# Causal attention with queries on partitions: one score pass, turned probabilities, values made with tokens on partitions

## The chip, the cores and the metric

The kernel runs on one core of one Trainium2 chip. The metric is device time in microseconds (us), from the first to the last instruction with what lies around them.

## What is computed

The reference is one block with a modulated causal attention and two layers of local attention with a gated MLP. Only the causal attention is touched. For each of 4 batches and 16 heads, with 1024 tokens and head size 64:

```
q, k, v = einsum('bsx,xAnh->Abnsh', layernorm(x) * (1 + ca) + sa, w);  q = q + q_bias
a = q k^T / 8 + relative_causal(q emb^T / 8)          # emb: 32 sines and cosines of the distance
a = softmax(where(tril, a, -1e9));  o = a v
x = x + ga * (o @ out_kernel * OUT_C + out_bias)
```

The kernel folds the relative positions into the contraction: a head's query and key vectors are 64 projected values and 32 (in the new kernel 64) position values. Matrix products are made in two fp32r parts, a high part and the rest ("low"), of each factor: hi*hi, hi*lo and lo*hi.

## The kernel before

**Data.** HH and HL (high and low part of the normalised input, features on partitions, 8 chunks of 512 tokens) and all of X stay on chip. Weights come from DRAM scratch, one pair of heads at a time. The work is a loop of 16 iterations of two pairs (L509, L624, L723, L808, L885), so 64 heads; pairs are indexed by a group of four heads and a batch.

**One head** is 12 steps (L30): a step (c, j) takes 128 keys (tile j) on partitions against up to 512 queries (half c), cut to the queries that are not masked, so that the widths are 512, 384, 256, 128 for c = 0 and four times 512, then 512, 384, 256, 128 for c = 1: 4,608 columns. The exps come out with keys on partitions, which is how the product with v wants them, but the row maximum must be known before: it is found in a pass of its own.

- Maximum pass of the next head (`max_piece`, L556, L771): 12 pieces of hi*hi scores with queries on partitions, 4,608 columns, masks added by a bf16 matmul (L566), reduced by DVE (L773). The 8 x 128 maxima are joined (L778), turned by PE (L572), negated (L782) and sent by DMA into row 96 of qh (L501); row 96 of kh is 1, so the matmul subtracts the maximum.
- Scores (`scores`, L574): three matmuls (L581 to L583) and a bf16 mask matmul (L585) on diagonal tiles, into two banks `st`.
- ACT (`exp`, L700) takes the exp twice, as fp32 into p32 (L707) and rounded into ph (L709). The low part p32 - ph is made by DVE (L789) in 8 steps and by POOL (L849) in 4, at the steps in BY_POOL (L443).
- Outputs (`outputs`, L588): three matmuls (L597, L598, L600) into `po`; the 128 columns of v are 64 values and 64 ones, so the row sums come out beside the output. ACT copies `po` to `ou` (L714).
- Denominators: SP sends a row of `ou` to `den` (L491), DVE takes the reciprocal (L794), SP writes it to DRAM (L494) and reads it back on 64 partitions (L496), POOL multiplies (`normalise`, L867). Per pair two matmuls with `wo` (L607), which DVE adds to X (L799).

**Projections** of the next pair go through one bank g0 in ten units (PROJ, L438) at the places in PROJ_AT: 4 of q, 2 of k, 2 of v, and 2 that turn v with PE (L548). DVE scales q (L754, L756), POOL adds the two position parts (L858), ACT makes the high part (L698), POOL the low part (L864). k: L686, L761. v: L689, L691, L768.

The order on each engine is written out by hand; engines meet by semaphores and each engine runs its queue in order.

## Time and profile before

| | |
|---|---|
| time, median of 3 runs | 2583.86 us (2581.35 to 2586.1) |
| the profiled execution | 2586.31 us, span 2584.5 us |
| busy, share of the span | PE 89%, PEld 67%, DVE 78%, ACT 63%, POOL 47% |
| mean granted PE clock | 0.949 of full speed |
| attention stage | 82.76 us (first projection) to 1568.5 us (last addition) |

Busy time of PE counts each matmul from its start to its modelled end, and neighbours overlap, so 89% does not say how full the array is: the distance from start to start of two neighbours does. DVE and ACT instructions overlap likewise by about 0.1 us.

### The profile page before, as it was taken

How to read it: one execution, taken by the hardware profiler on the slowest of the kernel's cores; microseconds unless marked ns; L12 is line 12 of the kernel's file. 1: busy time of each engine (PE TensorE's matmuls, PEld its weight loads, DVE VectorE, ACT ScalarE, POOL GpSimd, SP SyncE). 2: the span in 40 equal slices, each digit the busy share in tenths (PEclk: the TensorE clock that was granted, in tenths of full speed). 3: DMA queues.
4: the chain of work that ended last, by engine and by line, in shares of the span. 5: the costliest groups of instructions: out<-in, count | busy, mean ns of one | idle time of the engine just before them, and what ended most of it. 6: DMA issues, size and time to landing. Idle time of an engine off the chain costs nothing. (4 is left out here: it accounts for less than half of the span.)

```text
span 2584.5 us, 50243 instructions
## 1 busy us (share of the span) xinstructions
PE 2298.2 (89%) x14809; PEld 1737.5 (67%) x14875; DVE 2006.8 (78%) x3295; ACT 1633.3 (63%) x3896; POOL 1213.9 (47%) x903
## 2 busy tenths in 40 slices
PE   5599999999999999999999994788888878988877
PEld 2277777777777777777777771566665456766634
DVE  4488888888888888888888885787776567787755
ACT  2266666666666666666666661688886348888832
POOL 2255555555555555555555553344443124444410
PEclk9599999999999999999999996899999889899979
DMA  4000000000000000000000002011110001011100
GB/s 158 27 19 23 19 30 23 30 23 30 23 30 22 31 22 20 29 23 30 23 30 23 30 23 90 21 26 26 26 24 20 0 13 29 21 28 24 24 5 32
DMA packets 53093, 74.18 MB, mean 29 GB/s; under 512 B 24426, under 2 KB 31516, under 8 KB 52484
## 3 DMA queue, kind: packets, MB, share of 16 engines
q1 hardware_dynamic: 53060, 73.78, 9.7%
q8 instruction: 16, 0.26, 0.0%
q14 instruction: 17, 0.14, 0.0%
HBM read 48.32 MB, written 6.55 MB: 21 GB/s over the span
## 5 line engine op out<-in xcount | busy, mean ns | idle before, releaser
L707 ACT ACTIVATE p<-st 128x512 f32<-128x512 f32 (+3 forms) x769 | 377.1, 490 | 469.5 <-PE st L585 383.1
L773 DVE TENSOR_REDUCE mxp<-sm 128x1 f32<-128x512 f32 (+3 forms) x780 | 405.0, 550 | 120.2 <-PE sm L566 98.3
L849 POOL TENSOR_TENSOR pl<-p,ph 128x512 fp32r<-128x512 f32 (+1 forms) x256 | 294.2, 1149 | 348.3 <-ACT ph L709 326.3
L789 DVE TENSOR_TENSOR pl<-p,ph 128x512 fp32r<-128x512 f32 (+3 forms) x512 | 420.6, 838 | 18.1 <-ACT ph L709 15.9
L709 ACT ACTIVATE ph<-st 128x512 fp32r<-128x512 f32 (+3 forms) x769 | 373.4, 486 | 0.0
L1361 POOL TENSOR_TENSOR pb_l<-pb_l,rs_l 128x512 f32<-128x512 f32 x128 | 158.8, 1240 | 369.1 <-DVE rs_l L1309 369.1
L597 PE MATMUL po<-ph,vh 128*128 128x512 f32 (+3 forms) x769 | 312.2, 406 | 0.0
L600 PE MATMUL po<-pl,vh 128*128 128x512 f32 (+3 forms) x769 | 273.5, 356 | 9.7 <-DVE pl L789 9.7
L864 POOL TENSOR_TENSOR ql<-qf,qh 96x512 fp32r<-96x512 f32 x132 | 183.3, 1389 | 206.0 <-ACT qh L698 206.0
L563 PE MATMUL sm<-kh,qh 96*128 96x512 f32 (+3 forms) x780 | 271.9, 399 | 1.1 <-DVE mxp L773 1.1
L581 PE MATMUL st<-qh,kh 97*128 97x512 f32 (+3 forms) x769 | 267.9, 348 | 2.9 <-DMA qh<-mrow 2.9
L582 PE MATMUL st<-ql,kh 96*128 96x512 f32 (+3 forms) x769 | 268.6, 349 | 0.0
L583 PE MATMUL st<-qh,kl 96*128 96x512 f32 (+3 forms) x769 | 266.9, 347 | 0.0
L598 PE MATMUL po<-ph,vl 128*128 128x512 f32 (+3 forms) x769 | 265.1, 345 | 0.0
L1191 ACT ACTIVATE pb_l<-s_ps_l,nm_l,r_l 128x128 f32<-128x128 f32 x512 | 226.9, 459 | 0.0
L858 POOL TENSOR_TENSOR qf<-qf,qt 32x512 f32<-32x512 f32 x132 | 180.7, 1369 | 98.1 <-DVE qf L756 83.7
L600 PEld LDWEIGHTS po<-pl,vh 128*128 128x128 f32 x769 | 145.2, 189 | 48.4 <-DVE pl L789 30.1
L598 PEld LDWEIGHTS po<-ph,vl 128*128 128x128 f32 x769 | 146.3, 190 | 32.6 <-issue 15.3
L597 PEld LDWEIGHTS po<-ph,vh 128*128 128x128 f32 x769 | 147.9, 192 | 29.4 <-issue 15.3
L871 POOL TENSOR_TENSOR ot<-ou,rb 64x1024 f32<-64x1024 f32 x65 | 155.1, 2386 | 21.8 <-POOL pl L849 11.1
L563 PEld LDWEIGHTS sm<-kh,qh 96*128 96x128 f32 x780 | 154.2, 199 | 15.6 <-DVE mxp L773 3.7
L1092 PE MATMUL s_ps_l<-kT_l,qT_l 64*64 64x128 f32 x2112 | 151.0, 284 | 14.1 <-issue 10.8
(186 smaller groups left out, 5568.8 us busy)
## 6 DMA issues: line engine op xcount, KB each, us to landing
vs_l<-v_l SPq DMA_DIRECT2D x140, 128.0 KB, 2.3
wts<-split_weights SPq DMA_DIRECT2D x34, 512.0 KB, 3.4
rb<-denominators SPq DMA_DIRECT2D x64, 256.0 KB, 3.4
split_weights<-whl SPq DMA_DIRECT2D x2, 2048.0 KB, 7.0
wo<-in_wo_dram SPq DMA_DIRECT2D x34, 64.0 KB, 1.7
X<-in_xT_dram SPq DMA_DIRECT2D x1, 2048.0 KB
tab_of<-in_rot_dram SPq DMA_DIRECT2D x2, 1024.0 KB
out_dram<-X SPq DMA_DIRECT2D x4, 512.0 KB
```

Source lines behind the costliest of these rows:

```text
L563: mm = pe.matmul(out[:, 0:w], qh[slot][0:96, P * t:P * t + P], kh[slot][0:96, k0:k0 + w], start=True, stop=not diag)
L581: pe.matmul(out[:, 0:w], kh[slot][0:97, k], qh[slot][0:97, x], start=True, stop=False)
L582: pe.matmul(out[:, 0:w], kh[slot][0:96, k], ql[slot][0:96, x], start=False, stop=False)
L583: mm = pe.matmul(out[:, 0:w], kl[slot][0:96, k], qh[slot][0:96, x], start=False, stop=j < 4 * c)
L597: pe.matmul(out, hi, ph[:, s % 3, 0:w], start=(j == 0), stop=False)
L598: pe.matmul(out, lo, ph[:, s % 3, 0:w], start=False, stop=False)
L600: pe.matmul(out, hi, pl[:, s % 3, 0:w], start=False, stop=(j == 4 * c + 3)).then_inc(pv_done, 1)
L707: act.activation(p32[:, s % 3, 0:w], st[s % 2][:, 0:w], ACT.Exp)
L709: act.activation(ph[:, s % 3, 0:w], st[s % 2][:, 0:w], ACT.Exp).then_inc(pt_ready, 1)
L773: dve.tensor_reduce(mxp[:, par, p:p + 1], sm[p % 2][:, 0:PIECES[p][2]], AX.X, ALU.max).then_inc(mx_done, 1)
L789: dve.tensor_tensor(pl[:, s % 3, 0:w], p32[:, s % 3, 0:w], ph[:, s % 3, 0:w].bitcast(F32), ALU.subtract)\
L849: pool.tensor_tensor(pl[:, s % 3, 0:w], p32[:, s % 3, 0:w], ph[:, s % 3, 0:w].bitcast(F32), ALU.subtract)\
```

## The change

It replaces the whole of `add_attention`, its buffers and its preparation.

- A unit (`PAIRED`) is one 128-query tile of `scA` (1024 keys, two banks) and one of `scB` (512 keys): A has tiles 6, 7, 4, 5 and B tiles 0, 1, 2, 3, four units a head. Queries are on partitions. PE makes the scores once, in three matmuls per 512 keys; DVE adds the triangle to the diagonal 128 columns in PSUM and reduces the negated maximum; ACT makes one exp with that bias and gives the row sum.
- PE turns the 36 blocks of 128x128 exps of a head into three banks `turned`; ACT copies the high parts out, DVE makes the low parts from the same bank.
- Outputs: the stationary operand is 64 columns v high and 64 columns v low, the moving one ph and pl of a pair of query tiles, 256 wide. ACT copies the two halves of `po` to `oh` and `ol`, POOL adds and normalises them.
- Projections: one unit in each of the four units of a head: two of q, then two of k (even heads) or v (odd heads). v is made with tokens on partitions for four heads at once. q has 128 rows; POOL makes both of its parts. The maximum's detour over PE, DVE and DMA is gone.
- Reciprocals come straight from the row sums; they go to DRAM in single elements.
- The four batches are written out: a loop of 4 iterations of 16 heads.

The diff, cut to its core (what it removes is in the code above):

```diff
+PAIRED = [(6, 0), (7, 1), (4, 2), (5, 3)]
+NP4 = len(PAIRED)
...
+PARTS = [(0, 0, 6, 0, 4, 0), (0, 1, 6, 4, 7, 0), (0, 1, 0, 0, 1, 3),
+         (1, 0, 7, 0, 4, 0), (1, 1, 7, 4, 8, 0), (1, 2, 1, 0, 2, 0),
+         (2, 0, 4, 0, 4, 0), (2, 1, 4, 4, 5, 0), (2, 1, 2, 0, 3, 1),
+         (3, 0, 5, 0, 4, 0), (3, 1, 3, 0, 4, 0), (3, 2, 5, 4, 6, 0)]
+NPARTS = len(PARTS)
...
+    a.v = [sb(f"vhl{r}", [P, TILES, SLOT, 2, DH], F32R) for r in range(2)]
+    a.ph = [sb("phA", [P, TILES, 2 * P], F32R), sb("phB", [P, TILES // 2, 2 * P], F32R)]
+    a.pl = [sb("plA", [P, TILES, 2 * P], F32R), sb("plB", [P, TILES // 2, 2 * P], F32R)]
+    a.p32 = [[sb(f"p32A{r}", [P, S]) for r in range(2)], [sb(f"p32B{r}", [P, CH]) for r in range(2)]]
...
+    FIRST = [("q", 1), ("q", 0), ("k", 0), ("k", 1), ("v", 0), ("v", 1), ("v", 2), ("v", 3)]
...
+        wv = sb("wv", [P, 2, 2, P], F32R)
...
+        sc = [ps("scA", (P, S)), ps("scB")]
+        turned = [ps(f"turned{k}") for k in range(3)]
+        po = ps("po")
+        g0 = ps("g0")
...
+        def projection(h, u):
+            if u < 2:
+                return "q", 1 - u
+            return ("k", u - 2) if h % 2 == 0 else ("v", 2 * (h // 2) + u - 2)
...
+            return (h % 2, u) in ((0, 3), (1, 1))
...
+                sp.wait_ge(rcp_ready, n + 1)
+                sp.dma_start(dinv[e].rearrange("(t p) -> p t", p=P), rcp[:, e, :],
+                             allow_slow_non_contiguous=True).then_inc(dinv_out, 16)
...
+                xh, xl = m.HH[:, chunk, :], m.HL[:, chunk, :]
+                if what == "v":
+                    for x in range(2):
+                        tokens = slice(P * (2 * (c % 2) + x), P * (2 * (c % 2) + x) + P)
+                        out = bank[:, 2 * P * x:2 * P * x + 2 * P]
+                        wh, wl = (wv[:, k, :, :].rearrange("p s w -> p (s w)") for k in range(2))
+                        pe.matmul(out, xh[:, tokens], wh, start=True, stop=False)
+                        pe.matmul(out, xh[:, tokens], wl, start=False, stop=False)
+                        mm = pe.matmul(out, xl[:, tokens], wh, start=False, stop=True)
...
+            def scores(u, s, qs, ks):
+                t = PAIRED[u][s]
+                rows = slice(P * t, P * t + P)
+                for k0 in range(0, P * (t + 1), CH):
+                    k = slice(k0, min(k0 + CH, P * (t + 1)))
+                    mm = three(sc[s][:, k], qh[qs][:, rows], ql[qs][:, rows], kh[ks][:, k], kl[ks][:, k])
+                mm.then_inc(sc_ready[s], 1)
...
+            def turn(n, u, l):
+                before = (u - 1 if l < 2 else u - 2)
+                done = NPARTS * n + parts(before % NP4, l)[-1] + 1
+                pe.wait_ge(pl_ready, done if before < 0 else done + NPARTS)
+                for k in parts(u, l):
+                    _, _, t, j0, j1, at = PARTS[k]
+                    src = p32[PAIRED[u].index(t)][u % 2]
+                    for j in range(j0, j1):
+                        mm = pe.transpose(turned[l][:, P * (at + j - j0):P * (at + j - j0) + P], src[:, P * j:P * j + P],
+                                          m.ident[:, :])
+                mm.then_inc(pt_ready, 1)
...
+            def outputs(tiles, h, r):
+                for x, t in enumerate(tiles):
+                    b = 0 if t >= 4 else 1
+                    for j in range(t + 2):
+                        cols = slice(0 if j <= t else P, 2 * P)
+                        to = slice(2 * P * x + cols.start, 2 * P * x + cols.stop)
+                        w = v[r][:, j, h, :, :].rearrange("p a d -> p (a d)")
+                        pe.matmul(po[:, to], w, ph[b][:, j, cols], start=(j == 0), stop=False)
+                        mm = pe.matmul(po[:, to], w, pl[b][:, j, cols], start=False, stop=(j == t + 1))
+                mm.then_inc(pv_done, 1)
...
+                scores(0, s, 0, 0)
...
+                        def next_scores(u, s):
+                            if u == NP4 - 1:
+                                pe.wait_ge(ql_ready, 2 * n + 3 + s)
+                            pe.wait_ge(exp_done[s], NP4 * n + u + 1)
+                            if u < NP4 - 1:
+                                scores(u + 1, s, e, h)
+                            else:
+                                scores(0, s, 1 - e, (h + 1) % SLOT)
+                        for u in range(NP4):
+                            if u % 2 == 0:
+                                projected(u)
+                                next_scores(u, 0)
+                                next_scores(u, 1)
+                                if u == 0:
+                                    pe.wait_ge(pl_ready, NPARTS * n + NPARTS)
+                                    if e == 0:
+                                        pe.wait_ge(out_taken, 2 * n + 1)
+                                    else:
+                                        pe.wait_ge(added, 2 * g + 1)
+                                    outputs((2, 4), (h - 1) % SLOT, r % 2 if h else 1 - r % 2)
+                                else:
+                                    pe.wait_ge(pl_ready, NPARTS * n + NPARTS + 6)
+                                    if e == 0:
+                                        pe.wait_ge(out_taken, 2 * n + 2)
+                                    else:
+                                        pe.wait_ge(added, 2 * g + 2)
+                                    outputs((0, 6), h, r % 2)
+                                for l in loads(u):
+                                    turn(n, u, l)
+                            else:
+                                next_scores(u, 0)
+                                projected(u)
+                                next_scores(u, 1)
+                                turn(n, u, 0)
+                                if has_product(h, u):
+                                    if e == 0:
+                                        pe.wait_ge(wo_in[1 - h // 2], 16 * it + 16)
+                                        pe.wait_ge(ot_ready, n + 3)
+                                    pe.wait_ge(out_taken, 2 * n + 3 - e)
+                                    product(po, e, 1 - h // 2)
+                                for l in loads(u)[1:]:
+                                    turn(n, u, l)
...
+                act.wait_ge(mx_ready[s], NP4 * n + u + 1)
+                act.activation(p32[s][u % 2][:, 0:w], sc[s][:, 0:w], ACT.Exp, bias=nm[:, s, u % 2:u % 2 + 1],
+                               accum_out=den[:, e, t:t + 1]).then_inc(exp_done[s], 1)
...
+            def high_parts(n, u, l):
+                act.wait_ge(pt_ready, len(LOADS) * n + LOADS.index((u, l)) + 1)
+                for k in parts(u, l):
+                    _, _, t, j0, j1, at = PARTS[k]
+                    src = turned[l][:, P * at:P * (at + j1 - j0)].rearrange("p (j w) -> p j w", w=P)
+                    act.activation(half_block(ph, t, j0, j1), src, ACT.Copy).then_inc(ph_ready, 1)
...
+                for rows, to in ((slice(0, DH), oh), (slice(DH, P), ol)):
+                    dst = to[DH * e:DH * e + DH, :].rearrange("p (a w) -> p a w", w=2 * P)[:, which, :]
+                    ins = act.activation(dst, po[rows, :].rearrange("p (a w) -> p a w", w=2 * P), ACT.Copy)
+                ins.then_inc(out_taken, 1)
...
+                        for u in range(NP4):
+                            projected(u)
+                            next_exp(n, u, 0, e)
+                            if u % 2 == 0:
+                                next_exp(n, u, 1, e)
+                                for l in loads(u):
+                                    high_parts(n, u, l)
+                                if u == 0:
+                                    take_out(2 * n + 1, slice(1, 3), 1 - e)
+                                else:
+                                    act.wait_ge(ot_ready, n + 2)
+                                    take_out(2 * n + 2, slice(0, 4, 3), e)
+                            else:
+                                high_parts(n, u, 0)
+                                next_exp(n, u, 1, e)
+                                for l in loads(u)[1:]:
+                                    high_parts(n, u, l)
...
+            def maximum(n, u, s):
+                w = P * (PAIRED[u][s] + 1)
+                dve.wait_ge(sc_ready[s], NP4 * n + u + 1)
+                dve.tensor_tensor(sc[s][:, w - P:w], sc[s][:, w - P:w], m.nat[:, :], ALU.add).then_inc(masked[s], 1)
+                dve.wait_ge(masked[s], NP4 * n + u + 1)
+                dve.tensor_reduce(nm[:, s, u % 2:u % 2 + 1], sc[s][:, 0:w], AX.X, ALU.max, negate=True).then_inc(mx_ready[s], 1)
...
+            def low_parts(n, u, l):
+                dve.wait_ge(ph_ready, NPARTS * n + parts(u, l)[-1] + 1)
+                for k in parts(u, l):
+                    _, _, t, j0, j1, at = PARTS[k]
+                    src = turned[l][:, P * at:P * (at + j1 - j0)].rearrange("p (j w) -> p j w", w=P)
+                    dve.tensor_tensor(half_block(pl, t, j0, j1), src, half_block(ph, t, j0, j1).bitcast(F32),
+                                      ALU.subtract).then_inc(pl_ready, 1)
...
+                dve.wait_ge(ot_ready, n + 2)
+                dve.reciprocal(rcp[:, e, :], den[:, e, :]).then_inc(rcp_ready, 1)
...
+                        for u in range(NP4):
+                            next_maximum(n, u, 0)
+                            if u % 2 == 0:
+                                next_maximum(n, u, 1)
+                                projected(u)
+                            else:
+                                projected(u)
+                                next_maximum(n, u, 1)
+                                if has_product(h, u):
+                                    add_product(po, 2 * g + e, e, (r - 1) % B if h < 2 else r)
+                                if u == NP4 - 1:
+                                    reciprocal(n, e)
+                            for l in loads(u):
+                                low_parts(n, u, l)
...
+            def split_q(count, c, qs):
+                x = slice(CH * c, CH * c + CH)
+                pool.wait_ge(qf_ready, count + 1)
+                pool.tensor_tensor(qh[qs][:, x], qf[:, 1 - c, :], a.zero[:, :].broadcast_to([P, CH]), ALU.add).then_inc(qh_ready, 1)
+                pool.wait_ge(qh_ready, count + 1)
+                pool.tensor_tensor(ql[qs][:, x], qf[:, 1 - c, :], qh[qs][:, x].bitcast(F32), ALU.subtract).then_inc(ql_ready, 1)
...
+                rows = slice(DH * e, DH * e + DH)
+                pool.wait_ge(out_taken, 2 * n + 4)
+                pool.tensor_tensor(oh[rows, :], oh[rows, :], ol[rows, :], ALU.add).then_inc(summed, 1)
...
+                pool.wait_ge(summed, n + 2)
...
+                pool.tensor_tensor(ot[rows, :], oh[rows, :], rb[rows, :], ALU.mult).then_inc(ot_ready, 1)
...
+                        pool.wait_ge(ot_ready, n + 2)
+                        split_q(2 * n + 2, 1, 1 - e)
+                        split_q(2 * n + 3, 0, 1 - e)
+                        pool.wait_ge(ql_ready, 2 * n + 4)
+                        combine(n - 1, 1 - e)
+                        if e == 1:
+                            pool.wait_ge(o_ready, 2 * g + 2)
+                        normalise(n - 1, 1 - e)
...
```

## Rows read from the trace of the kernel before

**Rows 1.** Windows of the attention stage: busy time and instructions of PE, PEld, DVE, ACT, POOL; granted clock; DMA
```profile
100.00:1540.00 1440.00, 1406.64 (x7596) 1107.48 (x7597) 1215.30 (x1990) 928.62 (x2040) 799.39 (x576) 0.99 0.08 25
```
**Rows 2.** Timeline of DVE (start, duration): the first output product of two pairs of heads
```profile
1494.54 0.75 DVE L799 SCALAR_TENSOR_TENSOR X<-g,gate,X 128x512 f32 x1
...
1538.91 0.75 DVE L799 SCALAR_TENSOR_TENSOR X<-g,gate,X 128x512 f32 x1
```
**Rows 3.** Timeline of PE: neighbours 512 wide, neighbours 256 wide, four transposes and their successor
```profile
1207.05 0.39 PE L581 MATMUL st<-qh,kh 97*128 97x512 f32 x1
1207.28 0.39 PE L582 MATMUL st<-ql,kh 96*128 96x512 f32 x1
...
1203.77 0.28 PE L598 MATMUL po<-ph,vl 128*128 128x256 f32 x1
1203.89 0.28 PE L600 MATMUL po<-pl,vh 128*128 128x256 f32 x1
...
1234.49 0.60 PE L548 MATMUL g<-ident,vt 128*128 128x128 f32 x4
1234.86 0.48 PE L597 MATMUL po<-ph,vh 128*128 128x512 f32 x1
```
**Rows 4.** Groups by form, 1000 to 1500 us, DVE: count, busy us, mean ns, idle before
```profile
L773 DVE TENSOR_REDUCE mxp<-sm 128x1 f32<-128x512 f32 x137 | 91.4, 681 | 7.9 <-PE sm L563 7.9
L773 DVE TENSOR_REDUCE mxp<-sm 128x1 f32<-128x128 f32 x45 | 12.9, 286 | 14.7 <-PE sm L566 14.7
L756 DVE SCALAR_TENSOR_TENSOR qf<-g,bias,qa 96x512 f32<-96x512 f32 x45 | 33.6, 747 | 1.5
...
L789 DVE TENSOR_TENSOR pl<-p,ph 128x384 fp32r<-128x384 f32 x44 | 67.7, 1539 | 3.3 <-ACT ph L709 2.5
```
**Rows 5.** Timeline of DVE: two reductions merged, 512 wide
```profile
1227.06 1.29 DVE L773 TENSOR_REDUCE mxp<-sm 128x1 f32<-128x512 f32 x2 [0.33 <-PE sm L563]
```
**Rows 6.** Timeline of ACT: an exp 512 wide and the next instruction
```profile
1203.01 0.60 ACT L707 ACTIVATE p<-st 128x512 f32<-128x512 f32 x1 [1.07 <-PE st L583]
1203.50 0.59 ACT L709 ACTIVATE ph<-st 128x512 fp32r<-128x512 f32 x1
```
**Rows 7.** Groups by form, 1000 to 1500 us, ACT and POOL
```profile
L707 ACT ACTIVATE p<-st 128x128 f32<-128x128 f32 x45 | 12.5, 278 | 45.7 <-PE st L585 45.4
...
L849 POOL TENSOR_TENSOR pl<-p,ph 128x512 fp32r<-128x512 f32 x67 | 86.1, 1286 | 88.5 <-ACT ph L709 80.7 <-POOL ql L864 5.4 <-PE po L600 2.4
L871 POOL TENSOR_TENSOR ot<-ou,rb 64x1024 f32<-64x1024 f32 x22 | 52.5, 2386 | 3.8 <-POOL pl L849 3.8
```
**Rows 8.** Timeline of ACT in the local attention: exps that also give a row sum
```profile
1730.21 0.45 ACT L1191 ACTIVATE pb_l<-s_ps_l,nm_l,r_l 128x128 f32<-128x128 f32 x1
...
1730.65 0.46 ACT L1191 ACTIVATE pb_l<-s_ps_l,nm_l,r_l 128x128 f32<-128x128 f32 x1
```
**Rows 9.** Timeline, ends of the stage: first projection, negated maxima of head 0, last product
```profile
82.76 0.80 PE L528 MATMUL g<-HH,wts 128*128 128x512 f32 x1 [11.27 <-DMA wts<-split_weights]
...
123.31 0.28 DVE L782 TENSOR_SCALAR mrow<-g 8x128 fp32r<-8x128 f32 x1 [0.47 <-PE g L572]
...
1567.80 0.75 DVE L799 SCALAR_TENSOR_TENSOR X<-g,gate,X 128x512 f32<-128x512 f32 x1 [2.17 <-PE g L676]
```
**Rows 10.** Timeline of POOL in the preparation: a memset, the position parts' low halves, high parts awaited
```profile
44.08 0.96 POOL L353 MEMSET rb<- 128x1024 f32 x1
...
50.78 9.24 POOL L361 TENSOR_TENSOR kl<-ou,kh 32x1024 fp32r<-32x1024 f32 x4 [4.81 <-ACT kh L337]
```
**Rows 11.** DMA, 1000 to 1500 us: packets, MB, share of 16 engines; issues, KB, us to landing
```profile
q1 hardware_dynamic: 11984, 12.80, 8.3%
...
rb<-denominators SPq DMA_DIRECT2D x23, 256.0 KB, 3.4
...
denominators<-rcp SPq DMA_DIRECT2D x23, 4.0 KB, 1.4
```
**Rows 12.** Windows, in the local attention, same columns as rows 1
```profile
1720.00:1740.00 20.00, 17.18 (x183) 13.52 (x182) 15.71 (x29) 17.30 (x52) 9.97 (x8) 1.00 0.12 26
```

More of the change, by code:

```diff
@@ new lines, in three, with project @@
+                return pe.matmul(out, w_lo, x_hi, start=False, stop=True)
+            def project(bank, what, c, e, p, b):
+                chunk = 2 * b + (c if what != "v" else c // 2)
+                xh, xl = m.HH[:, chunk, :], m.HL[:, chunk, :]
[7 more added lines that the diff above has]
+                        mm = pe.matmul(out, xl[:, tokens], wh, start=False, stop=True)
+                else:
+                    w = e if what == "q" else 2
+                    mm = three(bank[:, :], wts[p][:, 0, w, :], wts[p][:, 1, w, :], xh, xl)
@@ new lines, in product @@
+            def product(bank, c, p):
+                pe.matmul(bank[:, :], wo[p][:, :], ot[:, CH * c:CH * c + CH], start=True, stop=True).then_inc(o_ready, 1)
+            pe.wait_ge(w_in[0], 16)
+            for k, (what, c) in enumerate(FIRST):
+                if k == 4:
+                    pe.wait_ge(wv_in, 32)
+                    pe.wait_ge(qf_ready, 1)
+                elif k == 5:
+                    pe.wait_ge(qf_ready, 2)
+                elif k == 6:
+                    pe.wait_ge(kl_ready, 2)
+                elif k == 7:
+                    pe.wait_ge(kl_ready, 4)
+                project(first_bank[k % 4], what, c, 0, 0, 0)
@@ L678, in _, with take @@
+            pe.wait_ge(pl_ready, NPARTS * HEADS + NPARTS)
+            pe.wait_ge(out_taken, 2 * HEADS + 1)
+            outputs((2, 4), SLOT - 1, 1)
+            pe.wait_ge(wo_in[1], 16 * ITERS + 16)
+            pe.wait_ge(ot_ready, HEADS + 3)
+            pe.wait_ge(out_taken, 2 * HEADS + 2)
+            product(po, 0, 1)
+            pe.wait_ge(vl_ready, 4 * ITERS + 4)
+            product(g0, 1, 1)
         @block.scalar
         def _(act):
[L680 to L683 removed]
+            def take(src, count, what, c, p, r):
+                act.wait_ge(g0_ready, count + 1)
```

641 lines of the change are left out of this document (214 added, 427 removed).

## The prediction

> **What bounds the kernel now.** I read the windows of the stages first: between 100 and 1540 us PE is busy in 1407 of 1440 us, at 0.99 of its clock, DVE in 1215, ACT in 929, POOL in 799 [rows 1]. Busy includes overlap, so next the timeline. The first product of two successive pairs stands 44.37 us apart [rows 2], so a head takes 22.19 us. The distance between neighbours on PE is its real price: 0.23 us for 512 columns, 0.12 for 256, 0.37 for four transposes, 0.09 each [rows 3]. A pass over 4,608 columns (six 512, two each of 384, 256 and 128) is about 2.2 us. A head has six such passes in scores and outputs (13.2), one in the maximum pass (2.2), 16 mask matmuls (about 2.1, 0.13 each, with the weight load that a short matmul doesn't hide), four units of projections (2.8), half a v turn (0.4), one product (0.5): 21.2 of 22.19 us. PE bounds the stage, and 1.0 us a head is handoffs.
>
> **PE after.** Scores: the eight tiles have 1, 1, 1, 1, 2, 2, 2, 2 pieces, 2.2 us a pass, three passes, 6.6. Outputs: 16 places 256 wide and 4 places 128 wide, twice (ph, pl), 40 matmuls at 0.12, 4.7 instead of 6.6, as high and low v share one matmul. Turns: 36 at 0.09, 3.3, new. Projections: two of q, one of k, one of v, 2.8, the same; product 0.5, the same. The maximum pass, all mask matmuls and the v turn go (4.7). Sum 17.9 us, 3.3 less than now.
>
> **DVE after.** A reduction 512 wide is recorded with 0.68 us, 128 wide with 0.29 [rows 4], so 1.03 ns a column on a base of 0.155; from start to start it takes 0.61 [rows 5], so the base is some 0.08 less where nothing is waited for. The mask addition (128 wide, in PSUM) has no row; the two ends are the 0.29 of the reduction and 0.45, twice its base more. I take 0.29 plus 0.05 for the handoff, because the reduction has the same length and bank. Mask and maximum then take 0.49 + 1.03 ns a column: 1.42, 1.55, 1.16, 1.29 for A and 0.62, 0.76, 0.89, 1.02 for B, 8.1 a head without overlap. Low parts, 12 pieces, 4,608 columns: 5.8. q 2 x 0.70 (0.75 recorded, less overlap), k 4 and v 2 per two heads at 0.69, the length of a 512-wide reduction, product addition 0.70, reciprocal 0.2: 4.4. Sum 18.3 us. Now it is 1215/64.9 = 18.7 us busy. What goes here is a collision too: the 384-wide low part takes 1.54 us where its width asks for 0.55 [rows 4], since it runs beside POOL; the reductions, which read PSUM, don't show it. The new low parts read one operand from PSUM. The Trainium skill, "GPSIMD Engine Reference", the table of interfaces at its head, says that GpSimd contends with DVE instructions that have two SBUF inputs; the trace agrees (1.54 against 0.55 us).
>
> **ACT after.** 0.49 us from start to start for 512 columns [rows 6], 0.83 ns a column by 0.60 and 0.28 [rows 6, 7]. An exp with a row sum stands 0.44 us before the next for 128 columns [rows 8], its readout included, so 0.33 + 0.83 ns a column: 6.5 a head for eight. High parts 4.8, four copies out of `po` 2.0, k 1.2, v 0.5: 15.0 us. **POOL**: a 512-wide operation 1.29, a 64x1024 one 2.39 [rows 7]; four and two, with gaps of 0.2: 11 us.
>
> So no engine has more than 18.3 us, but three meet in a ring: scores, mask and maximum, exp, turn, high part, low part, and low parts hold back the next turn into that bank and the next outputs. `scA` and `scB` are single, so the scores of a unit wait for the last exp. I lay one even head out with the queues in order; PE to DVE or ACT costs 0.2 (matmul tail), ACT or DVE to PE 0.25, ACT to DVE 0.05.
> - u0: PE projects 0 to 0.7, scores A to 2.1, B to 2.5, outputs to 4.8, turns to 5.5. DVE: mask and max A 2.3 to 3.9, B to 4.5, q to 5.2. ACT: exp A to 5.2, B to 5.75, high parts to 6.8, copies out to 7.7. DVE low parts to 7.6.
> - u1: scores A 5.5 to 6.6, q 7.3, B 7.8, turns to 8.7. DVE can take A only at 7.6, after the low parts, and is done at 8.7, q 9.4, B 10.25. ACT: exp A 9.8, high, exp B 11.1, high to 11.8. DVE low to 12.6.
> - u2: PE waits for q's bank to 9.7, projects k, scores to 12.1, and waits for the low parts of u0 and u1: outputs 12.85 to 15.2, turns 15.9. DVE from 12.5: A 13.8, B 14.8, k to 16.1, low to 17.7. ACT: exp A 15.0, B 15.7.
> - u3: scores A 15.9 to 17.2, k 17.9, B 18.2, turns and product to 19.6. DVE from 17.7: A 19.1, k 20.4, B 21.0, product 21.7, reciprocal, low parts to 23.4. PE may project again only at 20.7, when k has left g0.
>
> The next head starts at 20.7, but its low parts hold the outputs to 23.65, and DVE meets the next maximum at 23.3 instead of 2.3: 21.0 us for an even head. An odd head, with v for k (0.7 instead of 1.4 on DVE, twice), comes to 20.4 by the same steps. Mean 20.7. Every wait is at its shortest here, while today's head has 1.0 us over its sum; I add 0.3, mostly for DVE's and PE's queues: **21.0 us a head**, 1.19 less, 64 heads: -76 us.
>
> **Ends of the stage.** Today the first projection is at 82.76 and head 0 needs until 123.6, plus some 2 us of DMA, before its first score, with g0 emptied ten times by a chain of engines; PE runs at the lower level there, 0.80 us for a 512-wide matmul against 0.39 [rows 3, 9]. The new start has eight units, four of them into four empty banks: 1.3 us each at that clock, then v, scores near 96, first exps near 98.5. That is 27 us earlier; I count 25, for the first units at the low clock. At the end, 1567.8 is the last addition [rows 9]; today's tail is 16 us from the last copy out, the new one 14.5 (no first DMA, one addition of POOL more): -2. In the preparation POOL clears 14,336 elements a partition where it cleared 6,400 and four single rows: by 0.96 us for 1,024 it is done some 4 us later, inside the 4.8 us that it waits there for ACT [rows 10]. I count nothing; without that cover it is 4. Weight loads are as long as before and a head ahead. X, the later layers and masks cost nothing new: the same instructions.
>
> **Waits added.** Reciprocal to product: DMA to DRAM, 3.4 us back [rows 11], POOL's addition and product, due about 16 us after the reciprocal. The DMA out now has 1,024 single elements instead of 128 runs. A packet holds an engine 0.083 x 16 x 500 / 11984 = 0.055 us [rows 11]; over 16 engines that is 3.5 us more than nothing, against 1.4 today; eight times 1.4 is the upper end, 11.2. POOL is at q until 12.4 and multiplies at 15, so both fit nearly: 0 to 0.6 us in every second head; I take 0. SP has nothing urgent behind. The Trainium skill, "DMA: Bandwidth & Descriptors", its opening table, speaks against such writes: below 512 B a transfer is read, modified and written; no row shows one of 4 bytes.
>
> **Sum.** 2586.3 - 76 - 25 - 2 = 2483 for the profiled execution; the median lies 2.4 below it, so **2481 us**.
>
> **Rivals.**
> - *Closer packing* (0.12). Queue order costs less than in my layout and DVE's 18.3 us bound: 19.0 to 20.2 us a head, 2355 to 2430. For it: u0 and u1 leave DVE some 2 us idle. Against: in u2 and u3 it never waits, and PE waits for it.
> - *DVE's fixed cost* (0.14 short of a loss). Where results are waited for, neighbours don't overlap: if the 0.07 us between rows 4 and rows 5 is lost in 12 low parts and 8 others, the head is 22.4 us and little more than the start remains: 2525 to 2575. The Trainium skill, "VectorE: DVE Perf Modes", section on the TRN2 errata, gives 120 cycles plus one per element from PSUM; rows 4 agree for a recorded duration (0.67 by it, 0.68 measured), rows 5 show 0.61 from start to start.
> - *DVE as bound, slower* (0.10). Place: the maximum of A behind the low parts of the unit before, where everything hangs on DVE. Price: mask additions at 0.45 and low parts by recorded duration with a wait each, 0.16 x 8 + 0.1 x 12 = 2.5 us over 20.7, 23.2 a head: 2590 to 2625. It decides from 22.6 us a head, where 0.4 x 64 eats the 27 us of the ends. For it: no queue is as full. Against: rows 5.
> - *Clock* (0.04). PE now stands up to 1 us three times a head. A head at the lower of its two levels costs 18 us more; six of them take back the gain, a tenth gives 2595. Against: in the local attention PE is busy 17.18 of 20 us and keeps 1.00 [rows 12].
> - *The element writes* (0.03) don't spread over the engines: 56 us each, and the stage follows them: above 4500.
> - *It doesn't do what it says* (0.02): a wait in the written order ties two units together and the head stays at 22.2.
>
> Forecast itself 0.55: 20.2 to 21.7 us a head, 2430 to 2525. The range takes in most of closer packing and the fixed cost: 2400 to 2570. A measurement tells 0.2%, 5 us, from no change. Faster 0.80, same 0.03, slower 0.17.
>
> **What would show it.** A pair of heads about 42 us apart; PE near 18 us of issue a head; DVE busiest, idle under 2.5 us a head, its maxima starting right behind low parts; PE's idle in front of outputs on `pl`; first loop scores near 96 us; no wait of PE for `ot`. It is wrong if DVE's low parts or masks are much longer than 0.6 and 0.3 us, or if PE's clock falls.

## The result: slower by one per cent, where four per cent less was forecast

The changed kernel takes 2613.05 us (median of 4 runs, 2605.02 to 2616.89), the kernel before 2584.98 on the same chip: a ratio of 1.0099 (95% interval 1.008 to 1.0117). The forecast was 2481, its range ended at 2570. The profiled execution took 2613.06 us, with a span of 2611.3 and a mean granted clock of 0.926.

The windows of the changed kernel come first, in the columns of [rows 1]: the stage, then two heads, then one head.

```profile
100.00:1540.00 1440.00, 1269.61 (x8029) 1103.67 (x8028) 1101.58 (x2174) 942.34 (x2176) 584.12 (x373) 0.94 0.12 25
...
350.67:391.34 40.67, 39.39 (x260) 34.22 (x259) 35.35 (x71) 30.26 (x71) 18.92 (x12) 1.00 0.11 24
300.11:329.20 29.09, 21.36 (x131) 18.87 (x130) 16.92 (x34) 13.66 (x32) 9.31 (x6) 0.82 0.13 35
```

No engine is as full as before: PE fell from 1407 us to 1270, DVE from 1215 to 1102, and the clock from 0.99 to 0.94. Yet two of the new heads together take 40.67 us against 44.37 [rows 2], 20.3 each, with PE busy in 39.4 of it at full clock: the new layout is as fast as hoped there. The third row is another head, 29.09 us long, with PE busy in 21.4. So the time is lost in some heads only. SyncE sends each head's reciprocals to DRAM once, so its timeline ticks once a head:

```profile
237.95 0.37 SPq L461 DMA_DIRECT2D denominators<-rcp  x1
259.44 0.37 SPq L461 DMA_DIRECT2D denominators<-rcp  x1
278.63 0.37 SPq L461 DMA_DIRECT2D denominators<-rcp  x1
300.11 0.35 SPq L461 DMA_DIRECT2D denominators<-rcp  x1
329.20 0.37 SPq L461 DMA_DIRECT2D denominators<-rcp  x1
350.67 0.36 SPq L461 DMA_DIRECT2D denominators<-rcp  x1
369.86 0.37 SPq L461 DMA_DIRECT2D denominators<-rcp  x1
391.34 0.35 SPq L461 DMA_DIRECT2D denominators<-rcp  x1
419.19 0.37 SPq L461 DMA_DIRECT2D denominators<-rcp  x1
440.68 0.36 SPq L461 DMA_DIRECT2D denominators<-rcp  x1
459.86 0.37 SPq L461 DMA_DIRECT2D denominators<-rcp  x1
487.91 0.36 SPq L461 DMA_DIRECT2D denominators<-rcp  x1
```

The distances are 21.5, 19.2, 21.5, **29.1**, 21.5, 19.2, 21.5, **27.9**, and so on: the second head of every four takes 28.8 us on average instead of 19.2, 16 times, 154 us. A head in which the hardware loop jumps back takes 28.1 (459.86 to 487.91), 29.3 and 29.2 instead of 21.5, three times, 22 us. The list of waits from 60 to 1700 us (us in total, times, longest; rows that bear on it) names the first kind:

```profile
ACT vhl L671 <- PE g L511: 120.9, 16, 8.6
PEld g L509 <- DMA wv<-split_weights: 119.4, 16, 8.5
PE g L509 <- DMA wv<-split_weights: 115.6, 16, 8.3
...
DVE scA L770 <- issue: 20.9, 3, 7.6
```

PE stands 16 times in front of the v projection, up to 8.3 us (its weight load up to 8.5), for `wv`, a weight tile that is loaded once in four heads. Why it is late stands in SyncE's timeline, and what follows in PE's:

```profile
1043.53 0.37 SPq L461 DMA_DIRECT2D denominators<-rcp  x1
1052.17 0.45 SPq L464 DMA_DIRECT2D rb<-denominators  x1
1052.73 0.52 SPq L456 DMA_DIRECT2D wo<-in_wo_dram  x1
1053.35 0.60 SPq L444 DMA_DIRECT2D wts<-split_weights  x1
1054.04 1.25 SPq L451 DMA_DIRECT2D wv<-split_weights  x2
```

```profile
1052.40 0.38 PE L535 MATMUL turned<-ident,p32B 128*128 128x128 f32 x2
1059.83 0.58 PE L509 MATMUL g<-wv,HH 128*128 128x256 f32 x1 [7.04 <-DMA wv<-split_weights]
1060.21 0.41 PE L510 MATMUL g<-wv,HH 128*128 128x256 f32 x1
```

SyncE writes the reciprocals out, waits for that write, and only then issues the load back and the weights. The wait lasts 8.64 us, where the same write landed in 1.4 before [rows 11]. `wv` goes out 10.5 us after the write; PE wants it in the third unit of the next head, at 1052.8, and has it at 1059.8. The first matmuls behind the gap are long too: 0.58 and 0.41 us for 256 columns against 0.28 [rows 3]; the 16 stalled heads have granted clocks of 0.82 to 0.88, and PE is busy 21.0 us in them on average, against 18.7 in the other odd head at 1.00. So a wait of 7.2 us (115.6 over 16) costs 9.6. SyncE's waits between 800 and 1300 us:

```profile
SPq L464 <- DMA denominators<-rcp: 178.0, 19, 10.6
```

9.4 us on average, 19 times. The same 4 KB [rows 11] now leave as 1,024 single elements; the data queue's packets over the whole kernel rose from 53,060 to 113,652 by the two pages of the profile, and 64 heads times 896 more are 57,344 of them. Yet moving them takes little of the 8.64 us. The busy share of the DMA engines in 40 slices of 0.22 us, from the write at 1043.53 to the load back at 1052.17, and the queue's packets:

```profile
DMA  0000577000000000000000000000000000000000
q1 hardware_dynamic: 1040, 0.00, 5.4%
```

All 1,040 packets are recorded 0.9 to 1.6 us behind the issue; then the engines show nothing for 6.6 us, and only then has the write landed.

DVE's prices, which carried the forecast, came out as assumed (groups by form, 100 to 1540 us):

```profile
L785 DVE TENSOR_TENSOR plA<-turned,phA 128x512 fp32r<-128x512 f32 x310 | 211.7, 686 | 152.8 <-ACT phA L693 152.7
...
L770 DVE TENSOR_TENSOR scB<-scB,nat 128x128 f32<-128x128 f32 x249 | 72.4, 291 | 1.2 <-PE scB L498 0.2
...
L785 DVE TENSOR_TENSOR plA<-turned,phA 128x384 fp32r<-128x384 f32 x62 | 34.0, 548 | 0.0
```

A mask addition takes 0.291 us (0.29 was taken, and 0.05 for the handoff), a 384-wide low part 0.548 (1.54 before, [rows 4]). The ends of the stage, timeline of PE and DVE, against [rows 9]:

```profile
83.90 0.80 PE L496 MATMUL g<-HH,wts 128*128 128x512 f32 x1 [11.54 <-DMA wts<-split_weights]
...
92.49 0.39 PE L496 MATMUL scA<-kh,qh 128*128 128x512 f32 x1
```

```profile
1594.42 0.75 DVE L764 SCALAR_TENSOR_TENSOR X<-g,gate,X 128x512 f32<-128x512 f32 x1 [0.96 <-PE g L553]
```

The first scores stand at 92.5, where 96 was forecast; from the first projection to the last addition the stage takes 1511 us, before it took 1486.

### The profile page after: what moved, and what is told of

It reads as the page before. It is cut to its first block and busy times, and to the rows that moved or that the text cites. A ratio compares the mean times of both kernels' runs of the same rounds, so it can differ in the third digit from the quotient of the medians.

```text
span 2611.3 us, 47293 instructions
## 1 busy us (share of the span) xinstructions
PE 2205.7 (84%) x15519; PEld 1764.7 (68%) x15519; DVE 1915.9 (73%) x3536; ACT 1670.6 (64%) x4087; POOL 1014.6 (39%) x702
## 3 DMA queue, kind: packets, MB, share of 16 engines
q1 hardware_dynamic: 113652, 73.24, 11.5%
## 5 line engine op out<-in xcount | busy, mean ns | idle before, releaser
L679 ACT ACTIVATE p32A<-scA,nm 128x896 f32<-128x896 f32 (+3 forms) x257 | 245.4, 955 | 336.3 <-DVE nm L772 330.5
L785 DVE TENSOR_TENSOR plA<-turned,phA 128x512 fp32r<-128x512 f32 (+3 forms) x512 | 287.4, 584 | 157.2 <-ACT phA L693 157.1
L693 ACT ACTIVATE phA<-turned 128x512 fp32r<-128x512 f32 (+3 forms) x512 | 249.8, 514 | 32.9 <-PE turned L535 30.6
L772 DVE TENSOR_REDUCE nm<-scA 128x1 f32<-128x896 f32 (+3 forms) x257 | 263.4, 1025 | 8.7
L535 PE MATMUL turned<-ident,p32A 128*128 128x128 f32 x1664 | 244.4, 276 | 0.0
L547 PE MATMUL po<-phA,vhl 128*128 128x256 f32 (+1 forms) x902 | 222.2, 284 | 0.0
L548 PE MATMUL po<-plA,vhl 128*128 128x256 f32 (+1 forms) x902 | 214.2, 283 | 0.0
L496 PE MATMUL scA<-kh,qh 128*128 128x512 f32 (+3 forms) x514 | 200.0, 389 | 13.0 <-ACT p32A L679 13.0
L497 PE MATMUL scA<-kl,qh 128*128 128x512 f32 (+3 forms) x514 | 192.1, 374 | 0.0
L498 PE MATMUL scA<-kh,ql 128*128 128x512 f32 (+3 forms) x514 | 191.8, 373 | 0.0
L845 POOL TENSOR_TENSOR ql<-qf,qh 128x512 fp32r<-128x512 f32 x130 | 167.9, 1291 | 10.2
L857 POOL TENSOR_TENSOR ot<-oh,rb 64x1024 f32<-64x1024 f32 x65 | 154.3, 2374 | 42.6 <-DMA rb<-denominators 37.7
L851 POOL TENSOR_TENSOR oh<-oh,ol 64x1024 f32<-64x1024 f32 x65 | 154.1, 2370 | 17.0 <-ACT ol L700 10.4
```

Source lines behind the costliest of these rows:

```text
L496: pe.matmul(out, w_hi, x_hi, start=True, stop=False)
L497: pe.matmul(out, w_hi, x_lo, start=False, stop=False)
L498: return pe.matmul(out, w_lo, x_hi, start=False, stop=True)
L535: mm = pe.transpose(turned[l][:, P * (at + j - j0):P * (at + j - j0) + P], src[:, P * j:P * j + P], m.ident[:, :])
L547: pe.matmul(po[:, to], w, ph[b][:, j, cols], start=(j == 0), stop=False)
L548: mm = pe.matmul(po[:, to], w, pl[b][:, j, cols], start=False, stop=(j == t + 1))
```

## The experiments

Theory S, after this profile: the late `wv` load behind the element write costs the 154 us, the jump back the 22. Rival C: the load is slow by itself, for contention with other transfers. The kernel before is timed beside each group: 2587.98 us for experiments 1 to 4, 2588.84 for 5 to 8, 2588.00 for 9 and 10, 2583.22 for 11 and 12. Where no ratio is given, the time is that of one execution.

**1. `wv` ahead of SyncE's wait** (`e1_wv_early`). The load stands between the write and the wait for it.

```diff
+                if between:
+                    between()
                 sp.wait_ge(dinv_out, 16 * (n + 1))
...
-                        reciprocals(SLOT * it + h, h % 2)
+                        reciprocals(SLOT * it + h, h % 2, (lambda: load_wv(u)) if h == 0 else None)
...
-                            load_wv(u)
```

> Changed kernel, only the load of the v weights moved: it is issued right behind the write of the reciprocals of head 0 of four, before SP waits for that write to land (8.6 us or more). Theory S (the load stands in SP's queue behind a slow write): it is issued about 9 us earlier, lands before PE asks for it, and the second head of every four takes 19.2 us as the fourth does, instead of 27.7 to 30.1: 16 x 9.6 = 150 us less than 2613, so 2460 to 2475. Rival C (the load itself is slow, because of contention with instruction fetch and the other weights): PE still waits some us for wv in every fourth head and the time stays above 2540.

2549.78 us, ratio 0.9862 (0.9842 to 0.9882). The second heads shrink to 23.8 to 26.7 us, not to 19.2, and PE still waits for `wv`, up to 5.0 us:

```profile
828.55 0.37 SPq L461 DMA_DIRECT2D denominators<-rcp  x1
829.14 1.37 SPq L451 DMA_DIRECT2D wv<-split_weights  x2
839.33 0.51 SPq L466 DMA_DIRECT2D rb<-denominators  x1
```

```profile
840.77 0.58 PE L510 MATMUL g<-wv,HH 128*128 128x256 f32 x1 [2.96 <-DMA wv<-split_weights]
```

Issued 0.6 us behind the write, `wv` is there only 11.6 us later, 1.4 us after SyncE has seen the write land. The second heads take 25.1 us on average, so S explains 3.7 of the 9.6 us, and the time lies where rival C was expected (above 2540). The load is held up in SyncE's queue, and held up again while the write is out: in that time `wv` comes at 18 GB/s (830.55 to 839.33 us), where weights behind a landed write come at 126 (1052.2 to 1060 us in the change).

**2. The write in runs** (`e2_runs`). Each partition sends its 8 reciprocals as one run of 32 B, and POOL's product reads them through a strided view.

```diff
-sp.dma_start(dinv[e].rearrange("(t p) -> p t", p=P), rcp[:, e, :],
+sp.dma_start(dinv[e].rearrange("(p t) -> p t", t=TILES), rcp[:, e, :])
...
-pool.tensor_tensor(ot[rows, :], oh[rows, :], rb[rows, :], ALU.mult)
+pool.tensor_tensor(ot[rows, :].rearrange("r (t p) -> r t p", p=P),
+                   oh[rows, :].rearrange("r (t p) -> r t p", p=P),
+                   rb[rows, :].rearrange("r (p t) -> r t p", t=TILES), ALU.mult)
```

> Changed kernel, only the write of the reciprocals changed: 128 runs of 32 bytes instead of 1,024 single elements, POOL reads the rows in the other order through a strided view. Theory S: the write lands in some 1.4 to 2 us as in the kernel before, the wv load is issued 7 us earlier, 7 to 9.6 us of every fourth head go: 2460 to 2500. Rival C: as e1, above 2540. Rival P (POOL pays for the stride): its 64x1024 product becomes longer than 2.4 us; up to 5 us it is covered.

2438.63 us, ratio 0.9434 (0.9414 to 0.9454): 174 us less than the change as it was made, and faster than before. SyncE's timeline for one head, and its wait between 800 and 1300 us:

```profile
1016.20 0.32 SPq L461 DMA_DIRECT2D denominators<-rcp  x1
1017.63 0.45 SPq L463 DMA_DIRECT2D rb<-denominators  x1
...
1020.60 1.32 SPq L451 DMA_DIRECT2D wv<-split_weights  x2
```

```profile
SPq L463 <- DMA denominators<-rcp: 28.6, 24, 2.5
```

1.4 us from the write to the load back, no wait for `wv`, all heads 21.5 or 19.2, the clock 1.00 between 110 and 1340 us (0.94 in the change). The heads with a jump back take 24.3, 23.8 and 23.8 us, 2.5 over their pattern instead of 7.4. Of the 174 us, 16 x 9.6 = 154 are the second heads and 3 x 4.8 = 14 the jumps; the tail, which waits for one such write too, has 5 (from the last reciprocal to the last addition 15.8 us instead of 20.6). The strided view isn't free: POOL's product takes 3.03 us instead of 2.37, in time that POOL has to spare.

**3. The loop written out** (`e3_no_loop`). The loop of four iterations becomes four copies of its body on every engine.

```diff
-with pe.Fori(0, PAIRS // 2) as group:
+for group in range(PAIRS // 2):
```

> Changed kernel, only the loop of 4 iterations written out in all engines, so no jump back. Theory J (each of the three jumps back over a body of 16 heads costs 6.6 to 7.8 us): 22 us less, about 2591, and the heads of 28 to 29 us at the three jumps become 21.5. Rival: the stall comes from the first head of a group itself (weights of the new group, X of another batch): it stays at about 2613.

2579.61 us (10 runs), ratio 0.9973 (0.9961 to 0.9984), 33 us less than the change: the three jumps are gone (22 us) and each head is 0.15 us shorter (21.33 and 19.04), 10 us in all. The second heads stay at 27.3 to 30.3. So the jump is a second, smaller cause, apart from the first.

**4. The element write in the kernel before** (`e4_before_elements`).

```diff
-sp.dma_start(dinv[e].rearrange("(p t) -> p t", t=TILES), rcp[:, e, :])
+sp.dma_start(dinv[e].rearrange("(t p) -> p t", p=P), rcp[:, e, :],
...
```

> Kernel before, only the write of the reciprocals made in 1,024 single elements instead of 128 runs (the denominators then stand in another order, so each token is divided by another token's). It measures the disputed price by itself: landing 8 to 11 us instead of 1.4. Theory S: in the kernel before nothing urgent stands behind it in SP's queue, except the negated maximum of the next head, which PE waits for: between no change and some us a head. If it is no dearer than 3.5 us here, then the 8.6 us of the changed kernel are contention.

3100.54 us, 512 more than before: 8.0 us a head. The granted clock is 0.84 between 110 and 1340 us, before it was 0.99, so slower matmuls are part of the 8.0. Its waits between 800 and 1300 us, PE for the negated maxima that come by DMA too, POOL for the reciprocals, SyncE for the write:

```profile
POOL ot L872 <- DMA rb<-denominators: 127.2, 16, 9.7
PEld st L582 <- DMA qh<-mrow: 85.8, 16, 7.9
```

```profile
SPq L497 <- DMA denominators<-rcp: 140.4, 15, 10.6
```

The write takes 9.4 us there as well, on average, so its price doesn't hang on the new layout; what it costs hangs on who is queued behind it. The changed kernel has such a reader in one head of four.

**5. `wv` a head ahead** (`e5_wv_ahead`). The element write stays; `wv` is loaded at the end of the fourth head of four instead of the first, once more ahead of the loop.

```diff
-    load_wv(u)
...
 elif h == 2:
     load_w(1, u)
+else:
+    load_wv(now if r < B - 2 else sp.snap(group + 1) & 3)
```

> Changed kernel with the slow element write kept; the v weights of the next batch are loaded at the end of head 3 of four, a whole head before PE asks. In e1 the load was issued 9 us earlier, but right behind the element write, and PE still waited 3.6 us each time. Theory Q (the element write holds the DMA queue for some 9 us, and whatever is issued behind it lands behind it): here the load stands ahead of the next element write, PE never waits for it, all second heads take 19.2 us: 16 x 9.6 less than 2613, 2455 to 2470. What is left over e2 (2439) is the jumps back, 7 us instead of 2.5 each, 14 us, and the tail. Rival (the load is slow by itself): the wait stays.

2459.46 us, ratio 0.9497 (0.9474 to 0.952). The second heads take 19.2 us, while SyncE still waits 9.3 us for each write (176.8 us, 19 times). No wait for `wv` is left, here or in experiment 2, where the load stands at its old place; so rival C falls. The window from 110 to 1340 us, in the columns of [rows 1]:

```profile
110.00:1340.00 1230.00, 1178.43 (x7661) 1023.95 (x7660) 1051.11 (x2081) 897.68 (x2079) 559.93 (x355) 0.99 0.14 28
```

The granted clock is 0.99, with the DMA share at 0.14 (0.94 and 0.12 in the change): the clock fell with the stalls. The price of the write is hidden where nothing urgent stands behind it, except at the jumps. Those still cost 6.6 to 8.6 us, and here the profile shows where. At a jump, timeline of SyncE, then of DVE:

```profile
420.18 0.37 SPq L461 DMA_DIRECT2D denominators<-rcp  x1
430.12 0.47 SPq L464 DMA_DIRECT2D rb<-denominators  x1
```

```profile
428.86 0.30 DVE L773 TENSOR_TENSOR scA<-scA,nat 128x128 f32<-128x128 f32 x1 [6.44 <-issue]
```

DVE stands 6.4 us for nothing that the profile shows ("issue"), until 8.7 us after the write went out. The change has the same three times (the last row of its waits above): DVE goes on at 468.49, 841.63 and 1212.30, 8.6, 9.8 and 9.2 us after the writes at 459.86, 831.83 and 1203.11. In `e2_runs` there is no such row, and DVE waits 2.9 us for PE's scores at its first jump. The Trainium skill, "Runtime: NRT & Kernel Launch", section on instruction fetch mechanics, says that a taken branch out of the two-page window forces a DMA fetch of the target. The trace does record packets of instructions in that stall; this is their row from 423.5 to 428.9 us:

```profile
q14 instruction: 2, 0.02, 2.7%
```

Both stand before 426 us, and no row says which engine they feed. So the reading that the fetch is held up behind the elements as the weights are is argued from the times and from the jump's absence in experiment 3, and is not shown.

**6. Runs and no loop together** (`e6_runs_no_loop`), edits 2 and 3.

> e2 (reciprocals written in runs) and e3 (no loop) together. In e3 no loop gave 33 us: three jumps of 7 us and 0.2 us a head. In e2 the jumps cost only 2.5 us each. Theory: 3 x 2.5 + 64 x 0.18 = 19 us less than e2: about 2420. If the two don't share the jumps: 2406.

2424.92 us, ratio 0.9368 (0.9346 to 0.9389). Of the versions that leave nothing out it is the fastest, 6.3% under the kernel before.

**7 and 8. What bounds a head once the stalls are gone.** Both start from `e2_runs`. `e7_no_mask` leaves the mask additions out; `e8_less_pe` leaves the pass with the input's low half out of every projection, 0.93 us of PE a head.

```diff
-dve.tensor_tensor(sc[s][:, w - P:w], sc[s][:, w - P:w], m.nat[:, :], ALU.add).then_inc(masked[s], 1)
-dve.wait_ge(masked[s], NP4 * n + u + 1)
```

```diff
-pe.matmul(out, xh[:, tokens], wl, start=False, stop=False)
-mm = pe.matmul(out, xl[:, tokens], wh, start=False, stop=True)
+mm = pe.matmul(out, xh[:, tokens], wl, start=False, stop=True)
...
-mm = three(bank[:, :], wts[p][:, 0, w, :], wts[p][:, 1, w, :], xh, xl)
+pe.matmul(bank[:, :], wts[p][:, 0, w, :], xh, start=True, stop=False)
+mm = pe.matmul(bank[:, :], wts[p][:, 1, w, :], xh, start=False, stop=True)
```

> e2 without the eight additions of the triangle in PSUM a head (the scores of the diagonal tile aren't masked, so tokens see up to 127 later ones). Heads take 21.5 and 19.2 us in e2. DVE theory (the ring through DVE sets the period, as laid out): 8 x 0.33 = 2.6 us less DVE work, the even head falls by 1.5 to 2.6 us, the odd head until PE's 17.9 us stop it, some 0.8 to 1.2; about 2340 to 2370. PE theory: both heads stay within 0.3 us, time within 20 us of e2's 2439.

> e2 with PE's work cut instead: the projections leave out the low part of the input (two of three matmuls left, 0.93 us less PE work a head; q, k and v lose accuracy). DVE theory: the even head stays near 21.5, the odd one gives less than 0.5; over 2415. PE theory: 0.9 us from both heads, 2379.

`e7_no_mask` takes 2395.63 us, 43 less and outside what either theory expected (2340 to 2370, or within 20 of 2439); its heads take 20.6 and 18.7 us. `e8_less_pe` takes 2439.95, no change. Two of the heads of `e2_runs` read, in the columns of the windows:

```profile
338.79:379.46 40.67, 39.40 (x260) 34.23 (x259) 35.35 (x70) 30.26 (x71) 20.17 (x12) 1.00 0.11 32
```

PE is busy in 39.4 of 40.67 us, and yet 0.93 us less of its projections a head buys nothing; its scores and turns were not made shorter. DVE, busy in 35.35, is in the ring that bounds the head, but not alone: 8 x 0.29 us less of it gives 0.7 us a head, a third. The waits of both (100 to 1540 us; first without masks, then `e2_runs`) show who takes over, ACT's high parts:

```profile
DVE plA L782 <- ACT phA L692: 245.4, 224, 1.9
```

```profile
DVE plA L784 <- ACT phA L692: 143.9, 192, 1.1
```

**9. The load from another queue** (`e9_act_queue`). ScalarE issues `wv` at the start of the second head; its two halves go out 0.3 to 0.5 us before the element write of SyncE's queue and 0.2 to 0.5 us behind it. Rival Q: what `e1_wv_early` lost, it lost since one queue works in order. Theory E: the write holds the DMA engines, whoever asks.

```diff
-                            load_wv(u)
+                        if h == 1:
+                            load_wv(group if r < B - 1 else act.snap(group + 1) & 3)
```

> Changed kernel, the v weights loaded from ACT's own DMA queue at the start of head 1 of four, the same moment as in e1, while the element write is in flight on SP's queue. Theory Q (what waits is what stands behind the write in the same queue): the load lands in 3 to 5 us as elsewhere, PE doesn't wait, second heads take 19.2 to 20 us; about 2460 to 2475. Theory E (the write occupies the 16 DMA engines themselves, whoever asks): the load lands when the write does, PE waits 3 to 5 us as in e1; about 2550.

2546.13 us, as in experiment 1; 14 of the 16 second heads are at 23.4 to 25.8, the other two at 20.3 and 20.8, and PE waits for `wv` each time:

```profile
PEld g L508 <- DMA wv<-split_weights: 54.6, 16, 4.3
```

PE has `wv` 10.2 to 13.4 us after the write went out. Q falls: the other queue does not help. What is left of E is that a load is late while the write is out, whoever issued it. It is not the engines' own work on the elements, whose packets are over within 1.6 us in the change. No run loads `wv` from ScalarE beside a write in runs, so what that queue costs by itself isn't known.

**10 to 12. Number or kind.** Half the elements beside 128 runs of 16 B (`e10_half`); 512 elements alone, with half of the row written and read back (`e11_512_elements`); two writes of 128 runs of 16 B (`e12_short_runs`).

```diff
-sp.dma_start(dinv[e].rearrange("(t p) -> p t", p=P), rcp[:, e, :],
+sp.dma_start(dinv[e][0:CH].rearrange("(t p) -> p t", p=P), rcp[:, e, 0:4],
...
+sp.dma_start(dinv[e][CH:S].rearrange("(p t) -> p t", t=4), rcp[:, e, 4:8])
...
```

`e11_512_elements` has the first of the two new lines alone, `e12_short_runs` has the form of the second in both.

> Changed kernel, half of the reciprocals (512) written as single elements, the other half as 128 runs of 16 bytes in a second issue (these stand in another order, so half the tokens are divided by another token's sum). If the write's time goes by the number of elements (1,024 take 8.6 to 11 us), it lands after 4.5 to 6 us here, and the second heads lose about half: 23.5 to 25 us instead of 27.7 to 30.1; 2530 to 2560. If it is a fixed price of such a write, all stays: 2613.

> Changed kernel; only the reciprocals of tokens 0 to 511 are written, as 512 single elements, and read back (the outputs of the later tokens are multiplied by 0). In e10 512 elements and 128 runs of 16 bytes together took as long as 1,024 elements. Theory N (the price goes by the elements, and the short runs were dear in e10): landing in 4.5 to 6 us, second heads 22 to 25 us, about 2530. Theory F (a fixed price of a write in single elements, whatever their number): landing stays at 8.6 us or more and second heads at 27 to 30 us, 2600 to 2615.

> Changed kernel; the reciprocals written in two issues of 128 runs of 16 bytes each (they stand in another order, so tokens are divided by other tokens' sums). Theory N as above needs these runs to be dear: landing 4 us or more, second heads above 21 us. Theory F: runs of 16 bytes are like those of 32 in e2: 1.4 to 2.5 us, second heads 19.2 us, about 2440 to 2450.

They take 2638.87, 2578.01 and 2454.53 us, with second heads of 29.2 to 31.8, 26.6 to 29.0 and 19.2 to 20.2 us. The first is dearer than both theories expected, the second lies between N and F, the third 5 us above F. SyncE's wait for the write, between 800 and 1300 us, in the order of the experiments:

```profile
SPq L465 <- DMA denominators<-rcp: 193.0, 20, 11.8
```

```profile
SPq L464 <- DMA denominators<-rcp: 158.3, 20, 9.6
```

```profile
SPq L464 <- DMA denominators<-rcp: 41.7, 25, 4.0
```

On average 9.7, 7.9 and 1.7 us: half the elements cost 84% of the whole, and with short runs beside them a little more than the whole; 256 runs of 16 B cost little (2.5 us from the first issue to the load back, 1.6 with the runs of 32 B). So it isn't the number of bytes, and it isn't in proportion to that of elements: single elements are dear, with 1.5 us between 512 of them and 1,024. Two things differ between elements and runs, the size of a piece and its place: the elements of one partition land 512 B apart, those of a run side by side. No run here separates the two, and what delays the landing behind packets that are long over stays open.

## Why the prediction was wrong

- **The step that failed** is "Waits added". It bounded the landing of the element write at 3.5 and 11.2 us; 9.4 was measured, inside, but not for the reason given: the lower bound charged 0.055 us of an engine a packet, while the trace has the packets over within 1.6 us and the landing 7 us later. And it priced the landing for one reader alone, POOL's product, where it costs about nothing indeed (POOL waits for `rb` 37.7 us in 39 heads, and the heads of experiment 5 are as long as those of experiment 2). It went on with "SP has nothing urgent behind" and, in the ends of the stage, "Weight loads are as long as before and a head ahead". Both are wrong in one head of four: behind SyncE's wait stand `wo`, `wts` and `wv`, and `wv` is wanted 9.3 us after the write. With a write of 9.4 us it is issued only 10.5 to 13.2 us after it and is late by up to 8.3, 16 times: 154 us. Experiment 5 moves this one load and gives back 154 us with the write as slow as it was.
- **The same step, the engines.** It priced the write by what waits for it alone. Experiments 1 and 9 show more: loads that don't wait in SyncE's order come late too.
- **The loop.** No term stood for the jump back; the loop of the kernel before shows none. Its new body costs 2.5 us a jump and 7.4 with element writes, 22 us.
- **The heads** were near in size, and only in part right in mechanism: 21.5 and 19.2 us, 20.3 on average, against 21.0 and 20.4 laid out and 21.0 taken. DVE is busy 17.7 us a head (18.3), PE 19.7 by busy time with its overlaps. DVE's masks and low parts, and the end of the collision with POOL, came as priced. "DVE idle under 2.5 us a head" is nearly so, 2.7. But the layout let DVE never wait in the last two units, and in the change it waits 157.1 us for ACT's high parts (194 times, 2.4 us a head), and PE only 19.2 us in front of outputs on `pl`. Experiment 7 agrees: DVE's work counts for a third.
- **The ends.** Scores at 92.5 instead of 96: PE's clock came back to its upper level during the v projections (0.28 us for 256 columns from 90.0 us on), which the layout had left at the lower; for 24 matmuls of 256 columns that is some 2 us of the 3.5. The tail is longer by the element write: 20.6 us from the last reciprocal to the last addition, with 15.9 of DVE's idle in it, and 15.8 in experiment 2. The first projection, for which nothing was counted, stands 1.1 us later than before.
- **Sum with what was measured.** 64 x 20.34 = 1302 us, 154 for the second heads and 22 for jumps are 1478 of the stage's 1511; the 33 that remain are the start (8.6 to the first scores), the tail (20.6) and some 4 in between.
- **The rivals.** Closer packing gave 2355 to 2430 for heads of 19.0 to 20.2 us; without the stalls the kernel stands at the fast end of the forecast's own span (experiment 2, 2438.63) or just inside closer packing (experiment 6, 2424.92, heads of 20.2 us). DVE's fixed cost and DVE as bound did not come: neighbours still overlap (0.61 us between starts for 0.68 recorded). The clock fell to 0.94, yet as an effect: with the stalls gone it is at 1.00. The element writes were a rival as a fault of spreading, at 56 us each; the real one, a plain late landing with a load queued behind, had no chance of its own. The forecast gave a slower kernel 0.17, most of it for DVE and the clock: right sign, wrong place.

The forecast cites the Trainium skill, "DMA: Bandwidth & Descriptors", its opening table, that below 512 B a transfer is read, modified and written. The runs agree that small writes can be dear (SyncE waits 7.9 to 9.4 us on average), but behind runs of 32 B and of 16 B, which the same rule covers, it waits 1.2 and 1.7. The line runs here between single elements and short runs. For 512 columns from PSUM the forecast works out 0.67 us by the Trainium skill, "VectorE: DVE Perf Modes", section on the TRN2 errata; its figures give 0.66, an estimate, and 0.68 was measured.

## What to carry to other kernels

When a DMA gets slower, list everything that its queue issues behind the wait for it, with the time at which each is wanted; the cost is the latest of them, not the reader of this transfer. Don't send reciprocals element by element if a run of a few elements from each partition can be sent and the reader can take a strided view: here that one line is worth 174 us. Count the heads one by one, by an instruction that occurs once in each: a mean over the stage (23.6 us a head) hides that three of four are fast.

## What was not expected of the hardware

- A write of 512 single elements to DRAM keeps SyncE waiting 7.9 us on average, one of 1,024 9.4, one of 128 runs of 32 B 1.2. Its packets are recorded in the first 1.6 us (1,024 elements, the write at 1043.53); for the rest of the wait the DMA engines show nothing.
- Loads from another engine's queue come late beside it: `wv` from ScalarE's kept PE waiting 16 times, 3.4 us on average. What that queue costs by itself was not measured.
- A jump back over a body of 16 heads costs 2.5 us, and 7.4 while such a write is out.
- PE's stalls of 7.2 us on average, once in four heads, go with granted clocks of 0.82 to 0.88 in that head and cost more than their own length, 9.6 us: PE is busy 21.0 us in such a head and 18.7 in one of the same work at 1.00.
